# Row maxima on two banks of their own, spread over the period ahead of an attention

### What is the reference?

```
q, k, v = split(xn @ W_q.T), split(xn @ W_k.T), split(xn @ W_v.T)   # 16 heads of 16, 512 tokens
attn = softmax(scale * q k^T, axis=-1)
x = x + a_alpha * ((attn @ v) merged @ W_o.T)
x = x + f_alpha * (silu(xf @ gate_w.T) * (xf @ hidden_w.T) @ out_w.T + out_b)   # swiglu
y = quantized(val * gelu(gate)) @ quantized(down_w).T + x                       # geglu, layer 1
# layers 2 and 3 (low rank update, layernorm) follow for all sequences in a last stage
```

### What was edited?

All 32 units of a batch become one flow, `maxima`, on banks 6 and 7 alone (the first batch's first 16 units also use the other banks). It starts in the last steps of the attention before, goes on through swiglu, norm L and geglu, and ends in the first eight steps of its own attention. Scores are always on banks 0, 1 and 4, 5. `norm_next` moves from steps 8 to 15 to steps 2 to 7; the first half of q and k moves to steps 8 to 10, the second half from norm L and geglu to the attention's last steps and norm F. The halves have tiles of their own, QT0 and QT1; QT0 shares memory with OTh and OTl. VectorE, not ScalarE, makes the high part of QT0. The first half of the attention output is transposed and split ahead of the last steps (`out_first`), and the load of the next x moves behind the first q and k.

```diff
+def maxima_bank(n, u):
+    return 2 * (u % 4) if n == 0 and u < LEAD else 6
...
 batch_order:
-    take(attn, LEAD - 2)
     nn = f["norm_next"](n) if more else idle(0)
-    alternate(8, (attn, 1), (nn, 1))
+    take(nn, 1)
+    alternate(6, (attn, 1), (mx, 1 if b else 4), (nn, 1))
+    run(mx)
     run(nn)
-    qk0 = f["qk_next"](n, 0, (0, 1)) if more else idle(0)
-    qk1 = f["qk_next"](n, 1, (6, 7)) if more else idle(0)
+    qk0 = f["qk_next"](n, 0, (6, 7)) if more else idle(0)
+    qk1 = f["qk_next"](n, 1, (0, 1)) if more else idle(0)
-    lead = f["maxima_lead"](n, (6,)) if more else idle(0)
+    mx = f["maxima"](n) if more else idle(0)
+    take(attn, 1)
     take(qk0, 1)
     take(attn, 1)
+    take(qk0, 2)
+    take(attn, 1)
+    run(qk0)
+    if more:
+        f["load_next"](n)
+    take(attn, 2)
+    f["out_first"](b)
+    alternate(3, (attn, 1), (mx, 1))
+    take(qk1, 1)
+    take(attn, 1)
     f["table"](ACT.Silu)
-    take(qk0, 1)
+    take(qk1, 1)
     take(attn, 1)
...
-    take(ffn, 5)
-    alternate(2 * FC - 4, (ffn, 1), (lead, 1), (ffn, 1))
+    take(ffn, 1)
+    alternate(2 * FC - 2, (ffn, 1), (mx, 1), (ffn, 1))
...
-    take(qk1, 1)
-    take(l1, 2)
-    run(qk1)
-    alternate(2, (l1, 2), (lead, 1))
-    alternate(4, (l1, 2), (lead, 1))
-    take(l1, 2)
+    alternate(2 * TT, (l1, 1), (mx, 1), (l1, 1))
...
 TensorE:
+            def maxima(n):
+                for u, (pair, t) in enumerate(units):
+                    if t == 0 and pair % (PAIRS // 2) == 0:
+                        pe.wait_ge(*stacks_loaded[pair // (PAIRS // 2)].at(n))
+                    unit(n, pair, t, maxima_bank(n, u))
+                    yield
+                    if u and u % (GP * TT) == 0:
+                        rows_turned(n, u // (GP * TT) - 1, 6)
                         yield
...
 attention, TensorE:
-                    pair, k = GP * g + i, BANKS[step][0][i]
+                    pair, k = GP * g + i, 4 * i
...
-                    scores(step, 0)
-                    if some:
-                        maxima(b, *next(later), some[0])
+                        scores(0, 0)
                     scores(step, 1)
                     if step:
                         products(step - 1)
-                    if kc == 2 and g:
+                    if step + 1 < HEADS:
+                        scores(step + 1, 0)
+                    if kc == G - 1 and g:
                         group_turned(g - 1, 2)
-                    if step in ROWS_AT:
-                        rows_turned(b, ROWS_AT[step], 2)
-                    if some:
-                        maxima(b, *next(later), some[1])
...
 VectorE:
+            def out_first(b):
+                if b + 1 < B:
+                    for wq in range(2):
+                        dve.wait_ge(*qk_stored[wq].at(b + 1, 0))
+                dve.wait_ge(*ot_turned.at(b, 0))
+                dve.tensor_copy(OTh[:, 0, :], psum[:, 2, :]).then_inc(*ot_high[0].up(b))
...
 the queue of transfers, qk_next:
-                    if n and wq == 0 and half == 0:
-                        sp.wait_ge(*mixed.at(n - 1, HEADS - 1))
+                    if n and wq == 0:
+                        sp.wait_ge(*mixed.at(n - 1, HEADS // 2 * (half + 1) - 1))
...
 ScalarE, qk_next:
+                if n:
+                    act.wait_ge(*mixed.at(n - 1, HEADS - 1))
```

More of the change, by code:

```diff
@@ L33 @@
 GP = G // 2
-LEAD = 8
-ROWS_AT = {5: 2, 9: 3}
+LEAD = 16
 SOFTMAX_SCALE = 0.25
@@ L123, in first_batch_order, with batch_order @@
     f["load_weights"]()
-    run(f["qk_next"](0, 1, (2, 3)))
+    run(f["qk_next"](0, 1, (0, 1)))
     run(f["v_next"](0, (4, 5)))
     f["rows"]()
-    lead = f["maxima_lead"](0, (0, 2, 4, 6))
+    mx = f["maxima"](0)
     for n in range(5):
         f["split_weight"](n)
-        take(lead, 4)
-    run(lead)
+        take(mx, 3)
+    take(mx, LEAD - 14)
     f["quantize_down"]()
-def batch_order(f, b, tail):
+    return mx
+def batch_order(f, b, tail, mx):
     n = b + 1
@@ L161, in batch_order @@
     take(nv, 1)
-    take(qk0, 1)
+    take(qk1, 1)
     take(fin, 1)
-    take(qk0, 1)
+    take(mx, 1)
+    take(qk1, 1)
     na, nb = f["norm"](b, "F", 0), f["norm"](b, "F", 1)
@@ L191, in batch_order @@
     take(nb, 1)
-    take(qk1, 2)
     take(hyp, 1)
+    take(mx, 1)
     take(na, 2)
@@ L310, in cond_seq @@
             OTl = sb("OTl", [P, KC, T], F32R, s)
+        with ExitStack() as s:
+            sb("below_QT0", [P, 4 * T], F32, s)
+            QT0 = sb("QT0", [P, 2, 2, T], F32R, s)
         with ExitStack() as s:
@@ L401, in cond_seq @@
         qk_summed = signal("qk_summed", halves)
-        qt_high = signal("qt_high", halves)
+        qt_high = [signal(f"qt_high_{h}", range(2)) for h in range(2)]
         qt_low = signal("qt_low", halves)
@@ L425, in cond_seq @@
         ot_turned = signal("ot_turned", range(KC))
-        ot_high = signal("ot_high", range(KC))
+        ot_high = [signal(f"ot_high_{c}") for c in range(KC)]
         ot_low = signal("ot_low", range(KC))
@@ L590, in rows_turned, with unit @@
                 free[k] = max_rows.at(b, g)
-            def maxima(b, pair, t, k):
+            def unit(b, pair, t, k):
                 bank(k)
@@ L600, in maxima @@
                 free[k] = free[k + 1] = max_reduced.at(b, (pair, t))
[L602 to L610, removed]
+            def maxima(n):
[6 more added lines that the diff above has]
+                        rows_turned(n, u // (GP * TT) - 1, 6)
                         yield
                 yield
-                rows_turned(n, LEAD // G - 1, banks[0])
+                rows_turned(n, NG - 1, 6)
                 yield
@@ L676, in attention, with out_turned @@
                 yield
-                group_turned(NG - 1, 6)
+                group_turned(NG - 1, 2)
                 yield
-            def attn_out(b):
[L681 to L688, removed]
+            def out_turned(b, c, k):
+                pe.wait_ge(*on_made.at(b, 2 * c + 1))
+                bank(k)
+                for t in range(TT):
+                    tr = pe.transpose(psum[:, k, t * P:(t + 1) * P], ON[:, t, c * P:(c + 1) * P], ident[:, :])
+                tr.then_inc(*ot_turned.up(b, c))
+                free[k] = ot_low.at(b, c)
+            def out_first(b):
+                out_turned(b, 0, 2)
+            def attn_out(b):
+                out_turned(b, 1, 3)
                 yield
@@ L886, in tensor @@
             f = dict(constants=constants, norm=norm, norm_next=norm_next, split_qkv=split_qkv, qk_next=qk_next,
-                     load_weights=lambda: None, v_next=v_next, rows=lambda: None, maxima_lead=maxima_lead,
+                     load_weights=lambda: None, v_next=v_next, rows=lambda: None, maxima=maxima,
+                     load_next=lambda n: None, out_first=out_first,
                      split_weight=lambda n: None, quantize_down=quantize_down, loads=lambda b: None,
@@ L939, in qk_next @@
                 yield
+                if half == 0:
+                    yield from idle(3)
+                    return
+                if n:
+                    act.wait_ge(*mixed.at(n - 1, HEADS - 1))
                 for wq in range(2):
-                    if half or n:
-                        act.wait_ge(*qk_stored[wq].at(*((n, 0) if half else (n - 1, 1))))
                     act.wait_ge(*qk_summed.at(n, (half, wq)))
-                    act.activation(QT[:, wq, 0, :], psum[:, banks[wq], :], ACT.Copy).then_inc(*qt_high.up(n, (half, wq)))
+                    act.activation(QT1[:, wq, 0, :], psum[:, banks[wq], :], ACT.Copy).then_inc(*qt_high[1].up(n, wq))
                     yield
@@ L969, in rows_made_, with maxima @@
                 act.activation(MR[:, :], psum[0:2 * G, k, :], ACT.Copy).then_inc(*max_rows.up(b, g))
[L971 to L975, removed]
+            def maxima(n):
+                for u in range(len(units)):
+                    yield
+                    if u and u % (GP * TT) == 0:
+                        rows_made_(n, u // (GP * TT) - 1, 6)
                         yield
                 yield
-                rows_made_(n, LEAD // G - 1, banks[0])
+                rows_made_(n, NG - 1, 6)
                 yield
@@ L1005, in attn_out @@
             def attn_out(b):
-                for c in range(KC):
-                    act.wait_ge(*ot_turned.at(b, c))
-                    act.activation(OTh[:, c, :], psum[:, 2 + c, :], ACT.Copy).then_inc(*ot_high.up(b, c))
+                act.wait_ge(*ot_turned.at(b, 1))
+                act.activation(OTh[:, 1, :], psum[:, 3, :], ACT.Copy).then_inc(*ot_high[1].up(b))
                 yield
@@ L1227, in qk_next @@
                 yield
+                if half == 0 and n:
+                    dve.wait_ge(*ao_summed.at(n - 2, 1) if n > 1 else qk_stored[1].at(0, 0))
                 for wq in range(2):
-                    dve.wait_ge(*qt_high.at(n, (half, wq)))
-                    dve.tensor_tensor(QT[:, wq, 1, :], psum[:, banks[wq], :], QT[:, wq, 0, :].bitcast(F32),
```

(50 more changed lines are left out.)

59 lines of the change are left out of this document (28 added, 31 removed).

### What did one profiled run look like?

How to read it: one execution, slowest core, us unless ns; L and a number is a source line. 1 busy time by engine, 2 the same in 40 slices (tenths; PEclk the granted TensorE clock), 3 DMA queues, 4 the chain that set the end, 5 groups by cost and what they waited for, 6 DMA issues and landing times.

```text
span 1415.0 us, 17939 instructions
## 1 busy us (share of the span) xinstructions
PE 1134.1 (80%) x6538; PEld 738.6 (52%) x6538; DVE 892.4 (63%) x1535; ACT 637.8 (45%) x841; POOL 164.7 (12%) x233
## 2 busy tenths in 40 slices
PE   5348899789978988889888997898889988786552
PEld 4113666357634765376635663476437652674441
DVE  3565576566756675667666676667656764444897
ACT  1327225652466236732565246624663367334220
POOL 1610100010000100010001000100001000100455
PEclk9559999899999998999999999999999999997765
DMA  3940414121420432141323042134304221012421
GB/s 85 261 123 2 92 35 77 72 59 34 109 74 24 69 87 55 42 91 35 77 72 76 17 108 74 30 63 97 85 3 92 61 59 50 17 34 71 148 65 61
DMA packets 57845, 98.56 MB, mean 70 GB/s; under 512 B 9208, under 2 KB 27928, under 8 KB 57504
## 3 DMA queue, kind: packets, MB, share of 16 engines
q1 hardware_dynamic: 56000, 90.08, 25.8%
q0 software_dynamic: 1760, 7.34, 1.8%
HBM read 69.51 MB, written 27.30 MB: 68 GB/s over the span
## 4 chain that ended last, share of the span: by engine, by line
PE 57%; DVE 21%; ACT 8%; DMA 7%; issue 4%; SPq 2%; POOL 0%; POOLq 0%; ACTq 0%; DVEq 0%
PE psum L640 8%; PE psum L741 8%; PE psum L798 7%; PE psum L718 6%; PE psum L598 6%; DVE NM L1255 5%; DMA qk_parts<-QT 5%; PE psum L749 4%; PE psum L628 4%; ACT PR L990 4%; PE psum L804 3%; PE psum L526 2%; PE psum L558 2%; PE psum L783 2%; DVE y L1470 2%
## 5 line engine op out<-in xcount | busy, mean ns | idle before, releaser
L1255 DVE TENSOR_REDUCE NM<-psum 128x2 f32<-128x1024 f32 x256 | 306.9, 1219 | 149.5 <-PE psum L598 149.5
L990 ACT ACTIVATE PR<-psum 128x1024 f32<-128x1024 f32 x256 | 251.4, 1024 | 111.0 <-PE psum L628 87.7
L598 PE MATMUL psum<-KS,QS 48*128 48x512 f32 x512 | 132.2, 513 | 38.2 <-DMA KS<-qk_parts 19.4
L640 PE MATMUL psum<-PR,VA 128*32 128x512 f32 x1024 | 145.5, 642 | 6.6 <-ACT PR L990 6.1
L628 PE MATMUL psum<-QS,KS 50*128 50x512 f32 x512 | 112.0, 469 | 47.1 <-DVE NM L1255 40.3
L598 PEld LDWEIGHTS psum<-KS,QS 48*128 48x128 f32 x512 | 54.2, 203 | 124.3 <-issue 41.1
L1024 ACT ACTIVATE SG<-psum 128x512 f32<-128x512 f32 x64 | 38.1, 595 | 160.8 <-PE psum L749 160.8
L798 PE MATMUL psum<-WUP_high,Hh 128*128 128x512 f32 x256 | 109.3, 427 | 0.0
L798 PE MATMUL psum<-WUP_low,Hh 128*128 128x512 f32 x256 | 103.5, 404 | 0.0
L628 PEld LDWEIGHTS psum<-QS,KS 50*128 50x128 f32 x512 | 49.9, 198 | 98.1 <-DVE NM L1255 66.0
L1561 POOL CAST NMp<-NM 128x16 fp32r<-128x16 f32 x32 | 10.5, 329 | 724.5 <-DVE NM L1255 724.5
(11 more groups left out here) (191 smaller groups left out, 2337.3 us busy)
## 6 DMA issues: line engine op xcount, KB each, us to landing
qk_parts<-QT SPq DMA_DIRECT2D x32, 512.0 KB, 5.0
HW<-in_hyper SPq DMA_DIRECT2D x32, 512.0 KB, 3.8
QS<-qk_parts SPq DMA_DIRECT2D x96, 128.0 KB, 4.3
KS<-qk_parts SPq DMA_DIRECT2D x96, 128.0 KB, 4.1
XA<-in_x SPq DMA_DIRECT2D x8, 512.0 KB, 5.1
X<-in_x SPq DMA_DIRECT2D x8, 512.0 KB, 4.1
mid<-X SPq DMA_DIRECT2D x8, 512.0 KB, 2.7
x<-mid SPq DMA_DIRECT2D x8, 512.0 KB, 5.5
```

Source lines behind the costliest of these rows:

```text
L598: pe.matmul(psum[:, k + e, :], QS[rows, pair, t * P:(t + 1) * P], KS[rows, pair, :], start=True, stop=True, tile_position=(HALF * e, 0)).t ...
L640: mm = pe.matmul(psum[32 * j:32 * j + 32, 3, :], VA[:, kc, G * g + j, :], PR[:, kc % 2, j, :], start=kc == 0, stop=kc == TT - 1, tile_posi ...
L990: act.activation(PR[:, step % 2, 2 * i:2 * i + 2, :], psum[:, k:k + 2, :], ACT.Exp, scale=SOFTMAX_SCALE).then_inc(*exped.up(b, (step, i)))
L1255: dve.tensor_reduce(NM[:, g, t, 2 * i:2 * i + 2], psum[:, k:k + 2, :], AX.X, ALU.max, negate=True).then_inc(*max_reduced.up(b, (pair, t)))
```

### What were the times without the change?

| | |
|---|---|
| time, median of 3 runs | 1418.69 us (1411.93 to 1423.06) |
| the profiled execution | 1416.79 us, span 1415.0 us |
| TensorE (PE) | 1134.1 us, 80% |
| VectorE (DVE) | 892.4 us, 63% |
| ScalarE (ACT) | 637.8 us, 45% |
| GpSimd (POOL) | 164.7 us, 12% |
| mean granted TensorE clock | 0.913 |
| chain that ended last | PE 57%, DVE 21%, ACT 8%, DMA 7%, issue 4% |

### What was expected?

No engine was taken to fill the 52 us attention, while TensorE nearly fills swiglu. Attention 3 us net, swiglu minus 1.5, geglu 2.5 and split 1 give 5 us in about seven periods: 1419 to 1384 us, range 1345 to 1422.

### Did it help?

The kernel now needs 13.7% more time.

| | before | after |
|---|---|---|
| time, median | 1415.31 us | 1603.67 us (1601.79 to 1604.77) |
| ratio, 95% interval | | 1.1366 (1.128 to 1.1452) |
| span of the profiled execution | 1415.0 us | 1601.2 us |
| TensorE busy | 1134.1 us, 80% | 1223.1 us, 76% |
| VectorE busy | 892.4 us, 63% | 905.2 us, 57% |

A forecast was written before the change was run, and what follows sets the result against it.

The forecast's parts named there:

- a gain of 5 us a period: Whole repeated period of about 154 us: attention, swiglu, geglu and output split together save 5 us, for about seven periods.
- The attention gains 7 us: Attention, 52 us long: 3 us for fewer units plus 4 us for scores; 3 us net after TensorE's standing.
- 3 from fewer units at 0.5 us each: Attention: 10 units of row maxima in place of 16, about 0.5 us a unit, save 3 us.
- 4 from scores that leave the ring of banks shared with the units: Attention's first eight steps: scores no longer wait for three bank pairs shared with row maxima, saving 4 us.
- The late units make TensorE stand perhaps 4 us: Attention's end: next batch's units need q and k, 18.6 us of transfers against some 10 us available; costs perhaps 4 us.
- The early split of half the attention's output saves 1 us: Attention output: splitting half of it early saves about 1 us a period.
- Geglu gains 2.5 us: Geglu, TensorE busy 32.47 of 37 us: loses two q and k products and ScalarE's store waits, takes four units; saves 2.5 us.
- swiglu loses 1.5 us: Swiglu, TensorE busy 42.56 of 44 us: takes about 3 units more and gets 1.5 us longer.
- Seven periods alike: Whole kernel: the 5 us gain holds for about seven periods, 35 us in all.
- The strongest way to slower: Late units wait all 18.6 us of transfers, TensorE stands 10 us in seven periods: about 1440 us; slower by over 1%: 0.15.

### Why was the prediction wrong?

The prediction was 1384 us by a gain of 5 us a period; the kernel took 1603.67 us, 188 us more than before. The main cause that the runs show is where the units of row maxima now stand (a unit is two banks of scores, made by TensorE and reduced by VectorE). The largest part that a run isolates is the place of four units of the next batch ahead of swiglu, where they wait for the next q and k: with these late units alone moved into swiglu the kernel took 1541.28 us, 62 us less. The step that failed first is the price of this wait, put at 4 us a period where TensorE stood 7.8 to 10.2 us; and what the sum left out was larger than what it had.

- *The attention gains 7 us: 3 from fewer units at 0.5 us each, 4 from scores that leave the ring of banks shared with the units.* The first half did get shorter: steps 0 to 7 of batch 3 fell from 32.5 to 24.6 us, by 5.7 us if they are counted from the first product with v. But 5 units run there where 15 did, and the last two of the early seven stand right behind. Fewer units can explain all of it: with eight of the sixteen left out of the attention, the kernel before saved 0.83 us a unit. No run shows the 4 us for the ring. The nearest one, the kernel before with its units on one pair of banks and its scores on the others, took 1458.89 us, 3.1% more.

- *The late units make TensorE stand perhaps 4 us.* This term was mis-sized, and by the prediction's own numbers. It had two rounds of store and load, 18.6 us, against 10 us until the first late unit, which leaves 8.6; half of it was written off without a row for that. In the trace the chain takes 18.8 us in batch 3, the first late unit is reached 10.8 us after its start, and TensorE stands 8.08 us. That 18.6 met 18.8 is partly luck: the store of q took 2.8 us and not 5.0, the landing of q's loads is not in the chain at all, and the loads of k took 7.9 us and not 4.3. Steps 14 and 15 grew by 10.1 us: ahead of step 14's scores stands a unit that can't start, and scores that could start wait behind it. The Trainium skill, "Trainium Architecture — The Big Picture", section "Inside one NeuronCore", says that each engine has an instruction stream of its own and that engines meet only through semaphores; this trace agrees, in that TensorE's stream stood 8.08 us for a transfer to land, and the scores behind that unit stood with it.

- *What was not in the sum at all: the heap behind step 7.* The turns of the maxima, the norm and the transposings were moved into steps 2 to 7, and what was left over, two units and the transposing of four heads' maxima, runs in one piece ahead of step 8's scores. Three waits of 1.6 to 1.9 us stand behind each other there, TensorE is busy 2.94 of 8 us, and the matmuls that follow run at a granted clock of 0.57. Steps 8 and 9 grew by 9.8 us. With four turns of the maxima moved from here into swiglu they fell to 5.4 us together, which shows the cause; but the kernel took 1600.34 us, 3 us less, as swiglu grew by 7 us. With the late units moved as well it took 1527.1 us, 14 us less than with the late units alone moved.

- *The early split of half the attention's output saves 1 us.* The way from the last product to swiglu grew by 3.3 us instead. One unit stands there, on the banks that v needs. With it and the three others moved into swiglu this way took 14.1 us in batch 3, where it took 14.3 us before the change.

- *Geglu gains 2.5 us by losing the two q and k products, with four units more; swiglu loses 1.5 us by about three units more.* In batch 3 geglu took 0.8 us more, with three units more, and swiglu 0.3 us less, with one more (13 against 12). So these rows do not price swiglu's units; four units moved into it made it 5.8 us longer.

- *Seven periods alike.* The first batch has its own order: it keeps 16 units in its attention, four turns to a step on one pair of banks, and its period grew by 42.5 us. The prediction gave it no term. With the late units in swiglu, the heap spread and the first batch's units all ahead of its attention on four pairs of banks, that attention fell from 77.7 to 38.4 us, though 24 us came back ahead of it, so that the time fell by 15 us net.

- *The strongest way to slower was 1440 us.* It had the right wait and nearly its size, 10 us a period, and nothing of the rest.

With the late units and the heap moved into swiglu and the first batch's units ahead of its attention the kernel still takes 1512.45 us, ratio 1.0742, in middle batches 10 to 14 us a period more than before. About 11 us of it is swiglu (56.5 against 45.6 us in batch 3), which then holds 21 units where it held 12. Taking eight of the 21 out, with the first batch as the change has it, made swiglu 9.9 to 12.3 us shorter, 1.4 us a unit; in batch 3 half of that was TensorE's work and half its idle time. Nine units at 1.4 us would be 13 us, an estimate. The attention gave little back for that: in batch 3 it took 43.7 us from first to last product with 3 units, 47.6 us before the change with 16, and 39.5 us in the kernel before with 8 of the 16 left out. So something else in it takes time now, and the norm and the products of q and k that moved into it are the candidates; no run tried them alone.

An explanation of the two prices that fits, but that no run isolates: in the attention a unit shares time with the exponentials; in swiglu TensorE is busy 45.55 of 46.00 us without the eight. The pair of banks is not cleared by the runs either. The 3.1% (1.9 to 4.3%) that it cost the kernel before fell mostly on the five attentions whose first half ran at a granted clock of 0.59 to 0.75 (36.3 to 38.6 us); in the three at 0.95 that half took 31.8 us, against 30.6 to 32.5 before. And giving a unit's two banks back one by one, with both waits taken away, cut the wait for them from 56.1 to 14.4 us, raised the matmuls' time by 39 us, and left the time as it was (1526.52 against 1527.1 us). How much of the whole loss is the lower granted clock (0.847 on the mean against 0.913) stays open too: of the span's 186 us TensorE was idle for 97 and busy with the same 6538 matmuls for 89.

### What carries over to other kernels?

Before work is moved into an engine's ordered stream, ask for each place when its inputs land, and count the whole difference as standing time of everything behind it; a wait that the sum shows is not halved on a guess. Ask what spacing the work's buffers can bear: on one pair of banks units in a row began 2.2 us apart, of which TensorE worked 0.79 us. Count what a stage already holds before work is moved there: in swiglu, where TensorE had 0.45 us of 46 to spare with 13 units, each unit more cost 1.4 us, and taken out of the attention it had saved 0.83 us. Spreading work evenly over time is not the same as spreading it over idle time.

### What did the runs show of the hardware?

In the attention of batch 3 after the change TensorE stands in two holes, 5.1 of the 8 us from 663 to 671 us and all of the 8 us from 689.5 to 697.5, and behind each the granted clock was lower, 0.57 and 0.83. The matmuls of q with 512 columns started 0.43 us apart at 675.25, 675.67 and 676.10, at a granted clock of 0.57 over the stretch, behind the first hole; those of k at 679.73, 679.96 and 680.19, in a stretch at 1.00, 0.23 us apart. So the matmuls of q took nearly twice the time of those of k, for a hole that they did not make. The Trainium skill, "TensorE: Matmul & The Clock Gate", section "Wait — 56ns, not 53.3ns?", gives 426.7 ns from start to start at 1.2 GHz and 215.7 ns at 2.4 GHz for 512 columns; the rows here agree at the lower level (0.43 us) and lie a little above at the upper (0.23 us).

The two matmuls of a unit, on the two halves of the array, run beside each other when they are issued together: with both banks waited for at once all 256 pairs started together and held TensorE 131.4 us in all; with a wait for a bank in between, 86 pairs started more than 0.3 us apart and the total was 170.8 us, at nearly the same mean of one (509 and 516 ns).

In the kernel before with its units on one pair of banks, the same 140 matmuls of an attention's first half held TensorE 29.98 us at a granted clock of 0.68 (batch 1) and 22.61 us at 0.95 (batch 3).
